# GpSimd issues the three copies of the first four heads' later keys, SyncE the other fifteen

**Profiler page.** The page is one execution under the profiler, slowest core; times in us unless marked ns, Lnnn a source line. Parts: engine busy times, 40 slices in busy tenths (PEclk is TensorE's granted clock), DMA queues, the critical chain, the costliest instruction groups (busy, mean ns, idle before and its releaser), DMA issues.

```text
span 450.7 us, 9661 instructions; the slowest of 8 cores (445.8 to 450.7 us)
## 1 busy us (share of the span) xinstructions
PE 433.1 (96%) x3786; PEld 386.8 (86%) x3786; DVE 349.6 (78%) x712; ACT 281.9 (63%) x490; POOL 115.4 (26%) x197
## 2 busy tenths in 40 slices
PE   7989999999999999999999999999999999999995
PEld 6977778888888778798988998899998899988995
DVE  4658999999999977866766878567676778858776
ACT  4628899999999787635354664443354655546552
POOL 0520153022022100130000767114530045300443
PEclk9999999999999999999999999999999999999999
DMA  7387840110128110332053212200000000000001
GB/s 209 104 190 166 164 104 27 48 49 3 48 60 277 54 38 10 148 124 93 2 134 135 90 53 55 86 2 1 0 1 0 1 2 1 1 1 1 24 25 47
DMA packets 18829, 29.08 MB, mean 65 GB/s; under 512 B 3544, under 2 KB 13152, under 8 KB 18784
## 3 DMA queue, kind: packets, MB, share of 16 engines
q1 hardware_dynamic: 18768, 28.46, 22.5%
q10 hardware_dynamic: 16, 0.00, 0.0%
HBM read 21.11 MB, written 1.05 MB: 49 GB/s over the span
## 4 chain that ended last, share of the span: by engine, by line
PE 76%; DVE 9%; ACT 5%; DMA 4%; issue 2%; POOL 1%; SPq 1%; ACTq 0%; DVEq 0%
PE heads_ps_t L1717 11%; PE heads_ps_o L1733 6%; PE heads_ps_s L1691 5%; PE att_ps_t L500 5%; PE att_ps_o L404 5%; PE att_ps_o L405 4%; PE att_ps_o L406 4%; PE att_ps_s L404 4%; PE att_ps_s L405 4%; PE att_ps_s L406 4%; DMA q_stack<-mask 2%; DVE heads_score L1819 1%; PE mlp_ps_h L2035 1%; PE mlp_ps_o L2037 1%; PE mlp_ps_o L2035 1%
## 5 line engine op out<-in xcount | busy, mean ns | idle before, releaser
L1627 ACT ACTIVATE heads_prob<-heads_score,heads_row_min 128x1024 f32<-128x1024 f32 x64 | 73.5, 1148 | 15.8 <-DVE heads_row_min L1819 14.6
L1819 DVE CUSTOM_DVE_ANT_0 heads_score<-heads_ps_s,bias_bias 128x1024 f32<-128x1024 f32 x64 | 77.7, 1215 | 2.6 <-PE heads_ps_s L1691 2.6
L1717 PE MATMUL heads_ps_t<-ident,heads_prob 128*128 128x128 f32 x512 | 68.2, 275 | 2.5 <-ACT heads_prob L1627 0.9
L1717 PEld LDWEIGHTS heads_ps_t<-ident,heads_prob 128*128 128x128 f32 x512 | 57.9, 140 | 14.8 <-issue 4.7
L346 ACT ACTIVATE att_prob_hi<-att_ps_t 128x512 fp32r<-128x512 f32 x48 | 26.1, 595 | 49.8 <-PE att_ps_t L500 49.8
L1691 PE MATMUL heads_ps_s<-k_stack,q_stack 96*128 96x512 f32 x128 | 44.6, 429 | 2.4 <-DMA k_stack<-mask 1.4
L1825 DVE COPY heads_probT<-heads_ps_t 128x512 f32<-128x512 f32 x64 | 44.0, 687 | 2.2 <-PE heads_ps_t L1717 1.7
L1081 POOL TENSOR_TENSOR bias_bias<-bias_bias,bias_edges 128x1024 f32<-128x1024 f32 x8 | 19.1, 2393 | 98.4 <-DVE bias_bias L1067 98.4
L404 PE MATMUL att_ps_o<-v_hi,att_prob_hi 128*128 128x256 f32 x144 | 41.6, 289 | 0.0
L405 PE MATMUL att_ps_o<-v_lo,att_prob_hi 128*128 128x256 f32 x144 | 40.1, 278 | 0.0
L406 PE MATMUL att_ps_o<-v_hi,att_prob_lo 128*128 128x256 f32 x144 | 40.0, 278 | 0.0
(11 more groups left out here) (353 smaller groups left out, 1163.8 us busy)
## 6 DMA issues: line engine op xcount, KB each, us to landing
bias_bias<-adj SPq DMA_DIRECT2D x8, 512.0 KB, 4.1
mask<-adj SPq DMA_DIRECT2D x4, 1024.0 KB, 5.5
dir_adj_sb<-adj_turned SPq DMA_DIRECT2D x8, 512.0 KB, 3.5
k_stack<-mask SPq DMA_DIRECT2D x12, 256.0 KB, 4.6
q_stack<-mask SPq DMA_DIRECT2D x6, 384.0 KB, 7.0
mask<-L_gnn_w SPq DMA_DIRECT2D x2, 1024.0 KB, 9.6
x_a<-x SPq DMA_DIRECT2D x4, 256.0 KB, 4.7
out<-x_a SPq DMA_DIRECT2D x8, 128.0 KB, 1.7
```

What stands on the lines that cost most here:

```text
L1627: act.activation(prob[n % 2][:], score[n % 3][:], ACT.Exp, bias=row_min[n % 3][:], scale=-1.0, accum_out=sums[g % 3][:, h:h + 1]).then_inc ...
L1717: mm = pe.transpose(bank("turn", n, k)[:, c * P:(c + 1) * P], prob[n % 2][:, at:at + P], ident[:])
L1819: dve.tensor_tensor_reduce(score[n % 3][:], ps_s[n % 2][:], bias.bias[g % 2][:], 1.0, 3.0e38, ALU.add, ALU.min, row_min[n % 3][:]).then_in ...
```

**Old kernel.**

- time, median of 3 (us): 451.25 (450.09 to 451.84)
- profiled execution, time (us): 452.52
- its span, slowest core (us): 450.7
- spans of the 8 cores (us): 445.8 to 450.7
- PE / DVE / ACT / POOL busy (share of the span): 96% / 78% / 63% / 26%
- chain that ended last: PE / DVE / ACT / DMA: 76% / 9% / 5% / 4%
- k_stack copies, SyncE: 12 issues, 256 KB each, 4.6 us to landing (median)
- q_stack copies, SyncE: 6 issues of 384 KB, 7.0 us to landing (median), and 6 of 128 KB

**Reference program.**

```python
nx = _ln(x, ln1_g, ln1_b)
q = (nx @ wq + bq).reshape(b, s, H, HD).transpose(0, 2, 1, 3)
k = (nx @ wk + bk).reshape(b, s, H, HD).transpose(0, 2, 1, 3)
v = (nx @ wv + bv).reshape(b, s, H, HD).transpose(0, 2, 1, 3)
bias = jnp.where(adj_matrix > 0, 0.1 * edge_attr_matrix * adjf, -jnp.inf)[:, None]
scores = jnp.einsum('bhqd,bhkd->bhqk', q, k) / np.sqrt(HD) + bias
attn = jax.nn.softmax(scores, axis=-1)
out = jnp.einsum('bhqk,bhkd->bhqd', attn, v)
...
x1 = residual + (out @ wo + bo)
return x1 + mlp
```

**Change tried.** The group ("K", 0, 1), the second half of the keys of chunk 0, is left out of SyncE's loop. GpSimd waits for the same low part and issues its three copies ahead of the bias of the first tile, on a semaphore of their own. TensorE waits for that semaphore as well before the first scores, and SyncE before it loads the next weights.

```diff
@@ heads_project, sync @@
             for kind, c, k in COPIES:
+                if (kind, c, k) == ("K", 0, 1):
+                    continue
 
                 sp.wait_ge(low, AT[kind, c, k] + 1)
...
@@ heads_project, gpsimd @@
                 pool.tensor_copy(shift_wide[:, c, :], col[:, 1, c:c + 1].to_broadcast([P, P])).then_inc(wide_made, 1)
+            pool.wait_ge(low, AT["K", 0, 1] + 1)
+            stack_chunk(pool, k_stack, kT, K_PARTS, copied_by_pool, 0, slice(HALF, 2 * HALF))
             bias.make_bias(pool, 0)
...
@@ heads_and_mlp @@
+        copies_by_sync = [COPIES_OF - 1, COPIES_OF]
...
-            for landed in qk_in[:DC]:
-                sp.wait_ge(landed, 16 * COPIES_OF * PARTS)
+            for landed, copies in zip(qk_in, copies_by_sync):
+                sp.wait_ge(landed, 16 * copies * PARTS)
+            sp.wait_ge(first.copied_by_pool, 16 * PARTS)
             sp.wait_ge(qk_in[DC], 16 * DC * PARTS)
             preload.load(sp)
...
-                    pe.wait_ge(qk_in[h // GROUP], 16 * COPIES_OF * PARTS)
+                    pe.wait_ge(qk_in[h // GROUP], 16 * copies_by_sync[h // GROUP] * PARTS)
+                    if h == 0:
+                        pe.wait_ge(first.copied_by_pool, 16 * PARTS)
```

**Forecast.** The prediction took transfers, not an engine, to bound the stretch where the first stage hands over to the heads. Its terms summed to 0 to 1 us off, likeliest 0.4 us, giving 450.9 us, range 449.2 to 453.2 us.

**Effect.** Slower: a run takes 1.0% more time than it did.

The changed kernel takes 456.26 us (median) against 451.25 us; the ratio of the two is 1.0105, with a 95% interval of 1.0071 to 1.0139, so it is slower by 3.2 to 6.3 us. The profiled execution took 456.26 us, its slowest core's span is 454.5 us. The slowdown is on both dies: the median span of the cores is 449.8 us on one die and 450.3 us on the other, before 446.5 and 447.0 us.

A forecast was written before the change was run, and what follows sets the result against it.

The forecast's parts named there:

- Transfers bound the stretch, not an engine: Where the first stage hands over to the heads, TensorE waits on transfers: 1.45 us before first scores, 0.91 us at fifth head.
- The bytes stay the same, so landings can gain only what was idle, and the sum is 0 to 1 us off: DMA engines are nine tenths busy from 27.5 to 40 us; landings gain 0 to 1 us, likeliest 0.4 us.
- up to 1.45 us earlier: First scores gain at most 1.45 us, waited out again at the fifth head unless its queries land earlier too.
- The queries of heads five to eight leave 1.94 us earlier, with three issues gone: In SyncE's queue, nine k_stack issues take 5.83 us; without three, the queries behind them leave 1.94 us earlier.
- GpSimd's issues push the bias of the first tile by little: Three issues at 0.61 us or more push GpSimd's bias from 26.23 to about 27.4 us, ending before the scores needing it.
- The strongest way to slower is that GpSimd cannot issue while VectorE works, about 455 us: GpSimd's copies leave only after VectorE's value store, landing at 36.2 to 37.7 instead of 32.0 us; full lock one in ten.

**Why the prediction was wrong.**

**The main cause.** The kernel became slower, 456.26 against 451.25 us, because the copies that the next work waits for lost their place ahead of the others. The first scores need the later keys of the first four heads. Before, SyncE issued everything, and these 768 KB stood in its queue ahead of the next groups; those waited behind. With the keys on GpSimd, the next groups leave SyncE at the same moment and run beside them, on DMA engines that are full (a busy share of 1.0 before and after, at some 220 GB/s). The keys land 1.7 to 2.4 us later, measured from the start of VectorE's work on their low part; TensorE's wait before the first scores grows from 1.2 to 1.6 us to 3.2 to 3.8 us, and behind the longer wait its granted clock is at the lower level for some microseconds. When SyncE held the next group until GpSimd's copies had landed, that wait fell back to 1.0 to 1.5 us and the kernel took 454.6 us; when SyncE issued the keys itself and GpSimd another group beside them, it was 4.5 to 5.2 us and the kernel took 457.7 us. The Trainium skill's "DMA: Bandwidth & Descriptors", section "Queues, rings and completion order", says that each DMA engine takes turns, packet by packet, between the queues that have work for it. Both runs agree, by these waits: what was ahead in one queue becomes a sharer when it gets a queue of its own.

**Transfers bound the stretch, not an engine.** Right: the wait that ends last is that of the first scores for the copied keys, 3.2 to 3.8 us.

**The bytes stay the same, so landings can gain only what was idle, and the sum is 0 to 1 us off.** This is the step that failed. The bytes are the same and the engines as full (220 and 223 GB/s from 30 to 35 us on one core), but the step looked at the last group to land, and the needed keys were taken to land no later than before. Which group lands first was not asked, and that is what moved: the first scores came 2.38 us later on that core instead of up to 1.45 us earlier.

**The queries of heads five to eight leave 1.94 us earlier, with three issues gone.** They did not. SyncE's six remaining issues took 5.66 to 5.79 us on the two cores looked at, where nine had taken 5.71 to 5.83 us. It did not decide the outcome: with TensorE later, the fifth head waits no more, which gives back 0.3 to 0.9 us.

**GpSimd's issues push the bias of the first tile by little.** Right, and the price is near the bound: 1.89 us for the three issues where 1.83 was the bound, the bias done at 29.2 us on the slowest core, with the scores that need it at 33.4 us.

**The strongest way to slower is that GpSimd cannot issue while VectorE works, about 455 us.** The size was near by luck, the mechanism wrong. GpSimd began 0.3 us after the low part of the keys and issued the three in 1.89 us while VectorE worked. The copies left on time; they were late under way.

**The clock stood in no term.** The sum put TensorE's clock at nothing, and it fell. A wait of 1.2 to 1.6 us before the first scores left the granted clock at 1.00, one of 3.2 to 3.8 us was followed by a mean of 0.50 to 0.76 from 30 to 35 us, by core. With TensorE kept at work by transposes through the wait, the keys landed just as late, the clock stayed at 1.00, and the kernel took 454.6 us, a ratio of 1.0041 instead of 1.0105. So the late landing alone costs some 0.4%, about 2 us; the clock's fall adds 1 to 3 us, a size that the scatter of the runs leaves open. The clock stayed low for longer on some cores than on others: up to the first weighing of values (the product of the softmax weights and the values) the loss is 2.6 to 5.3 us by core, 5.1 us on the slowest, whose span sets the time.

**What to carry to other kernels.**

Where DMA engines are full, ask what the order in one queue does. Here it was a priority: the transfer that the next stage waited for landed first because the others stood behind it. Moving it to another engine's queue gave that priority up, and SyncE's six issues left took as long as nine had. If a transfer must be moved, the groups behind it can be held, and the hold has a price (here a wait of 2.3 to 3.0 us at the fifth head). And a wait of TensorE is to be priced with what its clock does afterwards: here some 2 us more of waiting cost 1.4 to 2.9 us again by the time the values were first weighed.

**What was not expected of the hardware.**

SyncE's issues of key copies became longer while GpSimd's copies were under way: a median of 0.69 us and up to 1.36 us on the slowest core, before 0.61 and 0.68 us. With SyncE held until those copies had landed, six issues took 3.81 us, 0.64 us each. What lengthens them was not tried.
